# Sums of the last tiles in PSUM with centred rows, full-height slot transposes, and an earlier place for the rows of ones

### What is the reference?

```python
mod = (_silu(L0_c) @ L0_wmod).reshape(L0_c.shape[0], 6, 1, -1)
sa, ca, ga, sb, cb, gb = ...
h = _layernorm(x, axis=-1) * (1 + ca) + sa
x = x + ga * _L0_attn_ref(h, w_qkv, b_qkv, w_out, b_out)      # causal softmax attention, 16 heads of 16
h = _layernorm(x, axis=-1) * (1 + cb) + sb
x = x + gb * _L0_ffn_ref(h, gate_weight, wi, wo)
# in _L0_ffn_ref:
gate = tokens @ gate_weight.T
probs = softmax(gate); top1_idx = argmax(gate)
ranks = jnp.cumsum(mask, axis=0) - mask                      # place of the token in its expert
mask = mask * (ranks < C)                                    # C = 320
h = gelu(einsum('ech,ehi->eci', dispatch_data, wi))          # 8 experts, 256 -> 1024 -> 256
expert_out = einsum('eci,eih->ech', h, wo)
ans = einsum('tec,ech->th', combine_weights, expert_out)
```

### Which lines change?

The rows of ones are written at the end of the first part of the prologue, not of the second. For the last four tiles TensorE adds x (a product with the identity) and the two halves of the output projection in one PSUM bank for each tile; the first half of the heads, known since the second group, is turned and multiplied early. VectorE takes the statistics from PSUM and subtracts only the mean; the gate is computed of centred rows and its result multiplied by the inverse root. ScalarE copies the sums to SBUF, scales the centred rows, and does three of the four pieces of the first expert's weight split earlier. The slot transposes of the third tile take all 128 rows, the unused ones zeroed once. The last two down products go slot tile by slot tile, as do scaling and addition.

```diff
 PROLOGUE_1 = [("normal", 0), ("turn_x", 0), ("normal", 1), ("first_qk", 0), ("turn_x", 1), ("values", 0), ("normal", 2),
-              ("first_qk", 1), ("mods",), ("values", 1)]
+              ("first_qk", 1), ("mods",), ("values", 1), ("ones_rows",)]
 PROLOGUE_2 = [("turn_x", 2), ("normal", 3), ("mods_signed",), ("first_qk", 2), ("turn_x", 3), ("gate_bias",), ("values", 2),
-              ("first_qk", 3), ("values", 3), ("ones_rows",)]
+              ("first_qk", 3), ("values", 3)]
 
 
...
-               ("gate_exp", 0, TAIL_TILES)]
+               ("gate_exp", 0, TAIL_TILES), ("turn_first", TAIL_TILES), ("turn_first", TAIL_TILES + 1)]
...
-    plan.append(("weigh", weigh[0], weigh[1]))
-    plan.append(("heads_out", weigh[0]))
-    plan.append(("turn_heads", weigh[0]))
-    for k in range(TAIL_TILES, NT + TAIL_LAG + 1):
-        plan.extend(tail_slot(k, TAIL_TILES, NT))
-    plan.append(("rank", TAIL_TILES, NT))
-    plan.append(("gate_exp", TAIL_TILES, NT))
+    a, b, c, d = range(TAIL_TILES, NT)
+    plan += [("keep_x", a), ("first_half", a), ("weigh", weigh[0], weigh[1]), ("heads_out", weigh[0]), ("split_first", 0), ("keep_x", b),
+             ("turn_first", c), ("turn_heads", weigh[0]), ("split_rest", 0), ("first_half", b), ("turn_first", d), ("keep_x", c),
+             ("turn_second", a), ("turn_second", b), ("first_half", c), ("second_half", a), ("turn_second", c),
+             ("second_half", b), ("keep_x", d), ("first_half", d), ("second_half", c), ("turn_second", d),
+             ("turn_centred", a), ("second_half", d), ("kept", a), ("turn_centred", b), ("gate", a), ("turn_centred", c),
+             ("gate", b), ("kept", b), ("turn_centred", d), ("gate", c), ("gate", d), ("split_first", 1), ("kept", c), ("kept", d),
+             ("root",), ("rank", TAIL_TILES, NT), ("gate_exp", TAIL_TILES, NT), ("scaled",), ("split_first", 2)]
...
+        last_turn = turn_of["turn_heads", NG * NB - 1]
+        late = [ring_bank[last_turn - 2], ring_bank[last_turn - 1]]
+        assert {*late, ring_bank[last_turn]} == {3, 4, 5}
+        SUM_BANK = dict(zip(range(TAIL_TILES, NT), (1, COUNT_BANK, *late)))
+        LATE_COUNT_BANK = 1
+        LATE_TURN_BANKS = (0, ring_bank[last_turn])
...
+                        pool.wait_ge(rows_scaled, TB)
+                        pool.wait_ge(x1_kept, TB)
...
+                if ev[0] == "split_first":
+                    if ev[1] == 0:
+                        act.wait_ge(max_scored, units_before[-1])
+                    split_weights(0, ev[1])
...
+                if ev[0] == "turn_first":
+                    i = ev[1] - TAIL_TILES
+                    act.wait_ge(first_turned, i + 1)
+                    if i < 2:
+                        act.wait_ge(projected, TAIL_TILES - 1 + i)
+                    else:
+                        act.wait_ge(first_added, i - 1)
+                    act.copy(oT_sb[:, i % 2, 0:P], bank[0][:, 0:P]).then_inc(first_copied, 1)
+                if ev[0] == "turn_second":
+                    i = ev[1] - TAIL_TILES
+                    act.wait_ge(second_turned, i + 1)
+                    if i < 2:
+                        act.wait_ge(projected, TAIL_TILES - 1 + i)
+                    else:
+                        act.wait_ge(rows_summed, i - 1)
+                    act.copy(oT_sb[:, i % 2, P:D], bank[LATE_TURN_BANKS[i % 2]][:, 0:P]).then_inc(second_copied, 1)
...
+                if ev[0] == "turn_centred":
+                    i = ev[1] - TAIL_TILES
+                    act.wait_ge(centred_turned, i + 1)
+                    act.wait_ge(gated, TAIL_TILES - 1 + i)
+                    act.copy(xhat2T[:, i % 2, :], bank[LATE_TURN_BANKS[i % 2]][:, 0:D]).then_inc(centred_copied, 1)
+                if ev[0] == "kept":
+                    t = ev[1]
+                    act.wait_ge(rows_summed, t - TAIL_TILES + 1)
+                    act.copy(x_sb[:, t, :], bank[SUM_BANK[t]][:, 0:D]).then_inc(x1_kept, 1)
+                if ev[0] == "scaled":
+                    act.wait_ge(logits_read, 2)
+                    for t in range(TAIL_TILES, NT):
+                        act.wait_ge(centred_turned, t - TAIL_TILES + 1)
+                        act.activation(heads[:, t, :], heads[:, t, :], ACT.Copy, scale=rstd[:, t:t + 1])\
+                           .then_inc(rows_scaled, 1)
...
+                    link(dve.tensor_tensor(logits[:, ts, :], gated_rows, wide(rstd[:, ts]), ALU.mult))
+                    dve.tensor_tensor(logits[:, ts, :], logits[:, ts, :], bias, ALU.add).then_inc(logits_read, 1)
...
+                if ev[0] == "split_rest":
+                    split_weights(0, ev[1])
...
+                if ev[0] == "second_half":
+                    t = ev[1]
+                    dve.wait_ge(rows_summed, t - TAIL_TILES + 1)
+                    link(dve.bn_stats(stats[:, t, :], bank[SUM_BANK[t]][:, 0:D]))
+                    link(dve.bn_aggr(mean_var[:, t, :], stats[:, t, :]))
+                    dve.wait_ge(second_turned, t - TAIL_TILES + 1)
+                    dve.tensor_scalar(heads[:, t, :], bank[SUM_BANK[t]][:, 0:D], mean_var[:, t, 0:1], None, ALU.subtract)\
+                       .then_inc(rows_centred, 1)
+                if ev[0] == "root":
+                    inverse_root(slice(TAIL_TILES, NT))
...
-            def finish_rows(e):
+            def scale_rows(e, tiles):
 
                 if e >= 2:
                     dve.wait_ge(rows_stored[e % 2], 16 * CT3 * (e // 2))
-                for st in range(CT3):
+                for st in tiles:
                     k = CT3 * e + st
...
+            dve.memset(slots_sb[P // 2:P, :, CT3 - 1, :], 0.0).then_inc(last_rows_zeroed, 1)
...
-            finish_rows(E - 1)
             for st in range(CT3):
+                scale_rows(E - 1, (st,))
                 add_rows(E - 1, st)
...
+                if ev[0] == "turn_first":
+                    t = ev[1]
+                    i = t - TAIL_TILES
+                    if i == 0:
+                        pe.wait_ge(oT_ready, TAIL_TILES)
+                        wait_read(pe, turn_of["turn_heads", 2 * NB - 1])
+                    else:
+                        pe.wait_ge(first_copied, i)
+                    pe.transpose(bank[0][:, 0:P], heads[:, t, 0:P], ident[:, :]).then_inc(first_turned, 1)
+                if ev[0] == "keep_x":
+                    t = ev[1]
+                    if t == TAIL_TILES:
+                        pe.wait_ge(x1_ready, TAIL_TILES)
+                        pe.wait_ge(x_biased, NT)
+                    if t == TAIL_TILES + 1:
+                        pe.wait_ge(counts_read, 1)
+                    if t >= TAIL_TILES + 2:
+                        wait_read(pe, last_turn - 2 + t - (TAIL_TILES + 2))
+                    pe.matmul(bank[SUM_BANK[t]][:, 0:D], ident[:, :], x_sb[:, t, :], start=True, stop=False)
+                if ev[0] == "first_half":
+                    t = ev[1]
+                    i = t - TAIL_TILES
+                    pe.wait_ge(first_copied, i + 1)
+                    pe.matmul(bank[SUM_BANK[t]][:, 0:D], oT_sb[:, i % 2, 0:P], w_o_sb[:, 0, :], start=False, stop=False)\
+                        .then_inc(first_added, 1)
+                if ev[0] == "turn_second":
+                    t = ev[1]
+                    i = t - TAIL_TILES
+                    if i == 0:
+                        wait_read(pe, last_turn)
+                        pe.wait_ge(first_copied, TB)
+                    if i >= 2:
+                        pe.wait_ge(second_copied, i - 1)
+                    pe.transpose(bank[LATE_TURN_BANKS[i % 2]][:, 0:P], heads[:, t, P:D], ident[:, :])\
+                        .then_inc(second_turned, 1)
+                if ev[0] == "second_half":
+                    t = ev[1]
+                    i = t - TAIL_TILES
+                    pe.wait_ge(second_copied, i + 1)
+                    pe.matmul(bank[SUM_BANK[t]][:, 0:D], oT_sb[:, i % 2, P:D], w_o_sb[:, 1, :], start=False, stop=True)\
+                        .then_inc(rows_summed, 1)
+                if ev[0] == "turn_centred":
+                    t = ev[1]
+                    i = t - TAIL_TILES
+                    if i < 2:
+                        pe.wait_ge(second_copied, i + 3)
+                    else:
+                        pe.wait_ge(centred_copied, i - 1)
+                    pe.wait_ge(rows_centred, i + 1)
+                    for ft in range(DT):
+                        mm = pe.transpose(bank[LATE_TURN_BANKS[i % 2]][:, ft * P:(ft + 1) * P],
+                                          heads[:, t, ft * P:(ft + 1) * P], ident[:, :])
+                    mm.then_inc(centred_turned, 1)
...
-                        rows = rows_of(st)
-                        mm = pe.transpose(bank[SLOT_BANKS[ft]][:, st * P:st * P + rows],
-                                          slots_sb[0:rows, e % SR, st, D + ft * P:D + (ft + 1) * P], ident[0:rows, 0:rows])
+                        mm = pe.transpose(bank[SLOT_BANKS[ft]][:, st * P:(st + 1) * P],
```

(110 more changed lines are left out.)

13 lines of the change are left out of this document (7 added, 6 removed).

### What did one profiled run look like?

The page is one execution under the profiler, slowest core; times in us unless marked ns, Lnnn a source line. Parts: engine busy times, 40 slices in busy tenths (PEclk is TensorE's granted clock), DMA queues, the critical chain, the costliest instruction groups (busy, mean ns, idle before and its releaser), DMA issues.

```text
span 729.4 us, 17162 instructions
## 1 busy us (share of the span) xinstructions
PE 654.1 (90%) x6747; PEld 380.8 (52%) x6747; DVE 542.3 (74%) x1430; ACT 453.8 (62%) x965; POOL 149.6 (21%) x229
## 2 busy tenths in 40 slices
PE   5787898999999999998999999999983399999994
PEld 4654452453334454434444344444532299999994
DVE  6674879788989987998999999853346267777762
ACT  1326454567777758777778877658853166666651
POOL 2000321222103224205233121101034101111212
PEclk9967988899999999999999999999996589999997
DMA  7436327442025133009500060000013744555100
GB/s 260 117 78 160 80 51 164 98 87 45 1 52 124 24 81 74 3 11 254 203 2 3 3 220 14 3 30 30 30 74 142 228 148 148 191 169 171 51 24 19
DMA packets 42131, 66.85 MB, mean 92 GB/s; under 512 B 3822, under 2 KB 31985, under 8 KB 41466
## 3 DMA queue, kind: packets, MB, share of 16 engines
q1 hardware_dynamic: 39746, 59.44, 29.3%
q0 software_dynamic: 2304, 6.31, 2.3%
HBM read 39.36 MB, written 26.78 MB: 91 GB/s over the span
## 4 chain that ended last, share of the span: by engine, by line
PE 74%; ACT 8%; DVE 8%; issue 4%; DMA 2%; POOL 2%; SPq 1%; POOLq 0%; ACTq 0%; DVEq 0%
PE bank L1337 15%; PE bank L1394 14%; PE bank L1426 14%; PE bank L1533 10%; PE bank L1516 8%; PE bank L1280 4%; ACT probs L886 4%; PE bank L1452 2%; PE bank L1499 1%; DVE chunk_max L1138 1%; DVE masked L1144 1%; PE bank L1318 1%; ACT stacks L865 1%; PE bank L1476 1%; PE bank L1309 1%
## 5 line engine op out<-in xcount | busy, mean ns | idle before, releaser
L886 ACT ACTIVATE probs<-bank 128x512 f32<-128x512 f32 (+3 forms) x640 | 293.9, 542 | 79.5 <-PE bank L1426 78.3
L1138 DVE TENSOR_REDUCE chunk_max<-bank 128x1 f32<-128x512 f32 x384 | 250.9, 685 | 27.3 <-PE bank L1394 25.9
L1394 PE MATMUL bank<-stacks 96*32 96x512 bf16 (+6 forms) x1849 | 202.4, 355 | 4.8 <-DVE chunk_max L1144 1.9
L1426 PE MATMUL bank<-stacks 104*32 104x512 bf16 (+5 forms) x1888 | 191.5, 348 | 7.5 <-DVE stacks L1170 4.4
L1337 PE MATMUL bank<-probs,v_sb 128*17 128x512 f32 (+3 forms) x1280 | 147.5, 533 | 2.4 <-POOL probs L772 2.3
L1394 PEld LDWEIGHTS bank<-stacks 96*32 96x32 bf16 (+1 forms) x1849 | 64.0, 95 | 141.2 <-DVE chunk_max L1138 64.6
L1144 DVE CUSTOM_DVE_ANT_0 masked<-bank,causal 128x128 bf16<-128x128 f32 (+3 forms) x256 | 120.5, 484 | 13.8 <-PE bank L1394 12.4
L1426 PEld LDWEIGHTS bank<-stacks 104*32 104x32 bf16 (+1 forms) x1888 | 68.2, 97 | 69.0 <-ACT probs L886 25.8
L772 POOL TENSOR_SCALAR_AFFINE_SELECT probs<-probs 128x512 f32<-128x512 f32 x64 | 40.6, 634 | 291.9 <-ACT probs L886 291.7
L1533 PE MATMUL bank<-w_split,acts 128*128 128x256 f32 x576 | 79.9, 284 | 0.0
L1533 PEld LDWEIGHTS bank<-w_split,acts 128*128 128x128 f32 x576 | 74.4, 190 | 1.5 <-issue 0.8
(11 more groups left out here) (146 smaller groups left out, 527.8 us busy)
## 6 DMA issues: line engine op xcount, KB each, us to landing
stacks<-qk_rows SPq DMA_DIRECT2D x6, 1536.0 KB, 12.7
w_raw<-w_in SPq DMA_DIRECT2D x8, 1024.0 KB, 5.1
w_raw<-w_down SPq DMA_DIRECT2D x8, 1024.0 KB, 8.1
qk_rows<-part SPq DMA_DIRECT2D x32, 192.0 KB, 2.8
slot_rows<-empty SPq DMA_DIRECT2D x1, 5140.0 KB, 30.4
slots_sb<-slot_rows SPq DMA_DIRECT2D x8, 514.0 KB, 4.0
qk_rows<-part SPq DMA_DIRECT2D x32, 128.0 KB, 2.4
stacks<-qk_rows SPq DMA_DIRECT2D x8, 384.0 KB, 4.4
```

Of the source, the lines that this page charges most:

```text
L886: act.activation(probs[:, s % 3, h, 0:width], of_ring(*ev)[:, 0:width], ACT.Exp)\
L1138: dve.tensor_reduce(to, src[:, 0:QB], AX.X, ALU.max).then_inc(max_read, 1)
L1394: mm = pe.matmul(bank[MAX_BANKS[u % 3]][j:j + step, 0:width], stack(g, 0)[0:KR, h, q0 + j:q0 + j + step], stack(g, 1)[0:KR, h, c * QB:c * ...
L1426: mm = pe.matmul(of_ring(*ev)[j:j + step, 0:QB - lo], stack(g, 1)[0:KR + MR, h, kt * P + j:kt * P + j + step], stack(g, 0)[0:KR + MR, h, b ...
```

### What were the times without the change?

| what | value |
|---|---|
| median of 3 executions | 731.25 us |
| the profiled execution, its span | 731.17 us, 729.4 us |
| TensorE matmul busy | 654.1 us (90%) |
| VectorE busy | 542.3 us (74%) |
| ScalarE busy | 453.8 us (62%) |
| share of the chain that ended last: TensorE, ScalarE, VectorE | 74%, 8%, 8% |
| granted TensorE clock, mean | 0.941 |

### Faster or slower?

Run time went down by 2.4%.

The kernel after takes 714.02 us, the median of 4 executions (711.64 to 715.24), against 730.96 us before: a ratio of 0.9763, 95% interval 0.9737 to 0.9788. It is 17 us faster, 2.4%, where 9.7 us were forecast, and lies outside the range of 718.5 to 726 us.

The account below looks back on a forecast made before the run. The prediction saw three changed stretches, each a chain of dependent work rather than a full engine: 2.5 + 6 + 1.2 = 9.7 us off 731.25, so 721.5 us, range 718.5 to 726; faster 0.91, same 0.05, slower 0.04.

Parts of the forecast that it names:

- the step that counted the full-height transposes as zero: Slot transposes of the experts' third tile, taken at all 128 rows: counted as zero gain in the sum.
- The second step that failed: After the gate logits: choice, scatter and slot loads keep their length; weight splitting and zeroing of the pads fall into that wait.
- The step on the chain of the last four tiles: Last heads to gate logits: 1.05 us a tile, logits read at about 551.3 instead of 557.80 us; 6 us saved.
- The step on the rows of ones: Prologue: first scores wait about 2.9 us for ScalarE's ones rows; about 2.5 us survives to the end of attention.
- The step on the end: Last expert: tile-by-tile scaling and adding brings the first scatter forward 0.84 us, plus a little for matmul order: 1.2 us.
- The way to a slower end: ScalarE's weight split and copies stall each last tile 2 us, prologue gain lost: about 733 us; slower given 0.04.

### Why the forecast fell short

The change made the kernel 17 us faster, 714.02 against 730.96 us, where 9.7 us were forecast. Three causes carry it, each measured alone: the new chain of the last four tiles with VectorE's wait for the scatter (723.96 us with it alone), the full-height slot transposes (724.96 us alone), and the earlier rows of ones (725.41 us alone). The three gains add up to 18.6 us without the end, more than the whole; each ratio is known to about half a per cent, and the clock's stretches fall differently in each kernel. So the account here goes by the traces of before and after, cut at the same instructions, where the stretches add up to the 16.8 us between the two spans.

The forecast went wrong at the step that counted the full-height transposes as zero, without a reason given. From the first up product (the first matmul of the first expert) to the last, the kernel after took 5.5 us less than the one before, which is most of the 7.1 us that were missed. It goes with the transposes: with them alone that stretch fell from 135.7 to 129.5 us, with the new chain of the last four tiles alone it stayed at 135.6 us. Before, the weight loads stood idle for 0.17 us each time they went over to 64 rows, and behind each change the next instructions were late, also on the way back to 128 rows. That was 0.52 us for each next expert (from one expert's slot transposes to the next's 17.09 against 16.56 us) on an engine that was busy for the whole of that time (125.0 of the 125 us from 590 us on, in the kernel before), so that all of it counts. Two kernels that differ in nothing but the weights' rows of the third tile's product, 128 or 64, took 726.68 and 733.64 us, with 16.74 and 17.39 us from one expert to the next, which shows that it is the rows. The transposes done at full clock, for six experts at 0.52 us each, and 0.36 us for those done in the first expert, make 3.5 us, which the rows explain. The other two of the 5.5 us come from the first expert, where TensorE ran at half clock (0.50, 1.2 GHz) for 8.6 us from its first slot transpose instead of 12.9 us. In the four traces with 128 rows it was 6.9 to 8.6 us, in the four with 64 rows 10.0 to 13.1 us; they do not overlap, one execution each, and the two kernels that differ only in the rows had 7.6 and 13.1 us. That the full height brings the clock back earlier is likely, and why it does stays open.

The second step that failed: the scatter and the slot loads behind the choice of experts were said to keep their length. From the placing of the last tokens to the first slot transpose they lost 1.8 us, 14.5 to 12.7. The weight splits were seen as work that falls into the wait and costs nothing; but beside VectorE's splits two of the four scatter instructions of GpSimd took 1.55 and 1.97 us in the kernel before, where all four took 0.97 us in the kernel after; that is 1.58 of the 1.8 us. With VectorE's wait for the scatter taken out of the kernel after, two of the four took 1.27 and 1.97 us again, and the way from the last placing to the first slot transpose 14.0 instead of 12.7 us.

The step on the chain of the last four tiles was right in its mechanism, and its size was off: 6 us forecast, 5.0 measured from the placing of the first 12 tiles' tokens in the experts' slots to that of the last four (23.6 to 18.6 us). The chain ran as forecast: 1.08 to 1.17 us a tile on VectorE (1.05 us forecast), the inverse root at once behind it, turning and gating hidden. What was left out of the sum is the price of the new products with x and with the first halves, which TensorE does in the chain ahead of the last heads (1.06 us): the last heads are copied 3.9 us after the first 12 tiles are placed, where it was 2.5 us.

The step on the rows of ones held: ScalarE wrote them in its idle time, the copy behind them waited for TensorE instead, and of the gain 2.5 us were forecast to survive to the end of attention; it was 2.5 us on average over three traces with the rows early and five without. That the numbers agree so closely is partly luck, since the three are spread over 2.6 us and the five over 1.8 us (the pair before and after has 3.2 us). At the first scores 4.6 us showed in that pair, but a kernel with the old prologue began them 2.4 us earlier than the kernel before, at a mean granted clock of 0.93 and 0.89 instead of 0.82 and 0.77 (20 to 45 us and 45 to 70 us).

The step on the end, where the last expert's rows are scaled and added tile by tile, held: 1.2 us forecast, 1.3 us measured from the last up product to the end (13.8 to 12.5 us).

The way to a slower end did not happen: it had each of the last four tiles wait 2 us for ScalarE's split or copies, and none did. Its time was given as about 733 us; 4 times 2 us lost and the 2.5 us of the rows of ones gone make 732.

### What carries over to other kernels?

A change that seems to add work to a saturated engine can take work off it: price the change of shape between neighbouring instructions, not only their sizes, and read the idle time ahead of the weight loads in the timeline before calling a partial tile cheap. Work put into another engine's wait is only free if it does not hold up the engine that the wait is for; look for the longest of several equal instructions and what ran beside it. And where the granted clock moves between executions, compare distances between two instructions inside a stretch of full clock, not the times since the start.

### What was not expected of the hardware?

A weight load of 64 rows among loads of 128 cost TensorE 0.17 us at the change, and 0.52 us for the two such transposes of an expert with the way back (0.65 us with plain products). A scatter instruction of GpSimd for the last four tiles took 0.97 us alone, 0.97 us beside a zeroing of VectorE, and 1.27 to 1.97 us when it started beside VectorE's two-input subtraction, which itself kept its time (three in 3.42 us beside the scatter, 3.50 us without it).

TensorE's clock, in stretches of 3 us (busy time of TensorE, its weight loads, VectorE, ScalarE and GpSimd, then the granted clock, share of the DMA engines, GB/s), kernel before:

```profile
586.00:589.00 3.00, 3.00 (x15) 3.00 (x15) 1.21 (x3) 1.91 (x4) 0.00 (x0) 0.51 0.53 169
589.00:592.00 3.00, 3.00 (x24) 3.00 (x24) 1.86 (x3) 1.84 (x4) 0.00 (x0) 1.00 0.00 0
```

and after:

```profile
572.00:575.00 3.00, 3.00 (x15) 3.00 (x14) 1.60 (x3) 2.01 (x5) 0.00 (x0) 0.56 1.06 240
575.00:578.00 3.00, 3.00 (x26) 3.00 (x24) 1.60 (x3) 2.61 (x7) 0.00 (x0) 1.00 1.05 371
```

Before, TensorE was busy throughout from 579.9 us, the first up product, and reached full clock at about 589 us; after, it was busy from 569.9 us and reached it at about 574.6 us. So 9.0 us of work at half clock went ahead of the rise in one kernel and 4.7 us in the other; the first had 64-row transposes among its products, the second had not. In 3 us at full clock TensorE began 24 to 26 products, in 3 us that were almost all at half clock 15.
